# The residual add of the horizontal scan phase on GpSimd instead of VectorE

## What was changed

GpSimd gets a program of its own in this phase: for each chunk it waits for the rectification (`evac`) and does the add. VectorE's wait for `evac` and its add are gone; it waits for `added` and takes the statistics as before.

```diff
+            @block.gpsimd
+            def _(pool):
+                with pool.Fori(0, NB) as b:
+                    for k in range(NCH):
+                        pool.wait_ge(evac, b * NCH + k + 5)
+                        pool.tensor_tensor(y[:, k % 2, :], y[:, k % 2, :], x_in[:, k % 4, :], ALU.add).then_inc(added, 1)
+
             @block.vector
...
                 def add(b, k):
 
                     m = b * NCH + k
-                    dve.wait_ge(evac, m + 5)
-                    dve.tensor_tensor(y[:, k % 2, :], y[:, k % 2, :], x_in[:, k % 4, :], ALU.add).then_inc(added, 1)
                     dve.wait_ge(added, m + 1)
```

## What the kernel has to compute

```python
def _dir_scan(xT, w_seq):
    def step(prev, xs):
        xr, wr = xs
        new = jnp.maximum(wr * prev + xr, 0.0)
        return (new, new)
    _, outs = jax.lax.scan(step, xT[0], (xT[1:], w_seq))
    return jnp.concatenate([xT[:1], outs], axis=0)
...
ctx = jnp.concatenate([lc, rc, uc, dc], axis=1)
out = jnp.einsum('bkhw,ck->bchw', ctx, conv_w) + conv_b[None, :, None, None]
return jnp.maximum(out, 0.0)
...
x = x + _L1_conv_ref(_gn(x), L1_conv_weights, L1_conv_conv_w, L1_conv_conv_b)
x = x + _L2_conv_ref(_gn(x), ...)
```

## Where the time went without the edit

| what | value |
|---|---|
| time, median of 3 runs | 12415.67 us (12401.14 to 12509.2) |
| span of the profiled execution | 12400.6 us |
| PE (TensorE) busy | 10369.1 us, 84% |
| DVE (VectorE) busy | 9276.6 us, 75% |
| ACT (ScalarE) busy | 3372.6 us, 27% |
| POOL (GpSimd) busy | 122.9 us, 1% |
| DVE busy from 5000 to 7000 us, in the horizontal phase | 1952.62 of 2000 us |
| granted TensorE clock in that stretch | 0.93 of full speed |

### Its profile

The page is one execution under the profiler, slowest core; times in us unless marked ns, Lnnn a source line. Parts: engine busy times, 40 slices in busy tenths (PEclk is TensorE's granted clock), DMA queues, the critical chain, the costliest instruction groups (busy, mean ns, idle before and its releaser), DMA issues. The chain is left out here.

```text
span 12400.6 us, 119088 instructions
## 1 busy us (share of the span) xinstructions
PE 10369.1 (84%) x36250; PEld 4340.7 (35%) x36250; DVE 9276.6 (75%) x10612; ACT 3372.6 (27%) x2892; POOL 122.9 (1%) x149
## 2 busy tenths in 40 slices
PE   8778678888887888788888777777789999899999
PEld 4533233333332333333333322222234444344444
DVE  7567699999998999999999855555578788333333
ACT  4210044444443111112111111111145555111111
POOL 0011100000000000000000000000000000000000
PEclk9889899999998999999999899999999999999999
DMA  9599888888886544434344399999965555899998
GB/s 320 186 308 349 261 209 220 220 223 228 229 229 193 173 131 134 131 129 135 131 130 134 121 283 284 283 271 277 279 195 183 178 183 182 245 306 308 307 306 289
DMA packets 1665811, 2753.65 MB, mean 222 GB/s; under 512 B 707555, under 2 KB 1241126, under 8 KB 1607078
## 3 DMA queue, kind: packets, MB, share of 16 engines
q1 hardware_dynamic: 1455782, 2056.83, 58.4%
q10 hardware_dynamic: 173056, 549.52, 11.5%
q0 software_dynamic: 36608, 143.15, 3.1%
HBM read 1921.32 MB, written 827.86 MB: 222 GB/s over the span
## 5 line engine op out<-in xcount | busy, mean ns | idle before, releaser
L1189 PE MATMUL dw_ps<-dw_tile,dw_diag 128*32 128x510 f32 (+1 forms) x12288 | 1482.1, 633 | 465.5 <-DVE dw_tile L1147 324.3
L1477 PE MATMUL at_ps<-at_rows,at_w 128*128 128x512 f32 x4096 | 1760.9, 593 | 38.2 <-DMA at_rows<-maps 38.2
L712 PE MATMUL ve_ps<-ve_S,keep_w_dir 128*128 128x512 f32 x2048 | 1143.3, 642 | 493.0 <-DVE ve_S L698 488.8
L1147 DVE TENSOR_SCALAR dw_tile<-dw_tile,dw_mean_b 96x1024 f32<-96x1024 f32 x1024 | 700.7, 745 | 809.8 <-DMA dw_tile<-x 809.8
L687 DVE TENSOR_TENSOR_SCAN ho_S<-ho_gate,ho_xn 128x1024 f32<-128x1024 f32 x512 | 1141.4, 2271 | 92.7 <-ACT ho_xn L919 48.5
L687 DVE TENSOR_TENSOR_SCAN ve_S<-ve_gate,ve_xn 128x1024 f32<-128x1024 f32 x512 | 1145.4, 2279 | 70.0 <-ACT ve_xn L807 55.1
L1522 DVE TENSOR_TENSOR at_f_in<-at_a,at_f_in 128x2048 f32<-128x2048 f32 x128 | 293.4, 2292 | 1185.2 <-ACT at_a L1499 1185.2
L693 DVE TENSOR_TENSOR_SCAN ho_M<-ho_gate,ho_S 128x1024 f32<-128x1024 f32 x512 | 1145.3, 2279 | 6.0 <-DVE ho_S L690 5.3
L693 DVE TENSOR_TENSOR_SCAN ve_M<-ve_gate,ve_S 128x1024 f32<-128x1024 f32 x512 | 1145.3, 2279 | 0.1
L712 PE MATMUL ho_ps<-ho_S,keep_w_dir 128*128 128x512 f32 x2048 | 1145.0, 643 | 0.0
L1477 PEld LDWEIGHTS at_ps<-at_rows,at_w 128*128 128x128 f32 x4096 | 775.2, 189 | 1023.3 <-issue 1023.3
(11 more groups left out here) (160 smaller groups left out, 10799.2 us busy)
## 6 DMA issues: line engine op xcount, KB each, us to landing
dw_tile<-x SPq DMA_DIRECT2D x768, 512.0 KB, 16.0
ve_gate<-gates SPq DMA_DIRECT2D x518, 512.0 KB, 5.6
at_rows<-maps SPq DMA_DIRECT2D x1024, 131.0 KB, 8.8
sp_xin<-x SPq DMA_DIRECT2D x128, 1024.0 KB, 7.9
iv_xin<-x SPq DMA_DIRECT2D x128, 1024.0 KB, 13.4
x<-iv_xin POOLq DMA_DIRECT2D x128, 1024.0 KB, 9.0
ve_img<-x SPq DMA_DIRECT2D x64, 2048.0 KB
pb<-ve_img SPq DMA_DIRECT2D x64, 2048.0 KB, 11.2
```

The costliest lines, as they stand in the source:

```text
L712: nc.tensor.matmul(out, w_pos[:, first + d, :], S[:, d, e], start=(d == 0 and extra is None), stop=False)
L1147: last = dve.tensor_scalar(part, part, mean_b[:, u, j:j + 1], None, ALU.subtract)
L1189: last = nc.tensor.matmul(o[:, :, w0:w1], diag[:, u, 3 * j + dx, :], tile[:, k % 4, j, 2 * h:2 * h + 2, w0 + dx - 1:w1 + dx - 1], start=(i ...
L1477: last = nc.tensor.matmul(ps[:, k % 2, h, :].rearrange("p (r w) -> p r w", w=W), w[:, p, :], rows[:, k % 4, 2 * h:2 * h + 2, 2 * p:2 * p + ...
```

## On the chip

Run time went up by 1.3%.

The kernel after takes 12596.17 us (median of 4 runs, 12591.05 to 12602.63) against 12420.8 us before (4 runs). The ratio over all runs is 1.0134, 95% interval 1.01 to 1.0167 (that of the two medians is 1.0141). It is slower by 1.3%.

The account below looks back on a forecast made before the run. VectorE, with hardly any idle time in the horizontal phase, was the bound. Removing 1.23 us from 256 steps would save 314 us; with adds waiting for scans 84 us, taken as 60 us: 12,355 us, range 12,110 to 12,560 us.

Parts of the forecast that it names:

- VectorE is the limit of the phase: Horizontal phase: VectorE has no idle time to speak of; removing its 1.23 us add from 256 steps alone saves 314 us.
- The add and the scans exclude each other: Horizontal phase: GpSimd's two-input add may not run beside VectorE's two-input scans, so most of the 314 us is lost.
- GpSimd's add takes between 1.23 us and a scan's 2.27 us, and the sum took 2.27 us: Estimated length of GpSimd's add; in the step's sum it runs from 9.06 us to 11.33 us.
- The copies and the statistics cover the first 1.4 us of the add: After the last scan, VectorE's copies and statistics run under the add; a step takes 11.33 us instead of 11.66 us.
- The rectified chunk is ready about 7.9 us into the step, inside the last scan: Within an 11.66 us step, the add's input is ready at 7.9 us, so the add waits until 9.06 us.
- The imagined overlap: Copies and statistics run on VectorE during the add's first 1.4 us, saving 84 us over 256 steps, taken as 60 us.
- The case that ends slower: Add ahead of a scan pair, or lasting 3.5 us: step about 12.5 us, 12,635 us; slower by over 1%: 0.23.

## Review

### Why the prediction was wrong

The main cause of the outcome: the add on GpSimd does not run beside VectorE's scans and small copies, so VectorE gave up a 1.23 us add and stands still for 2.02 us per add instead (517.1 us of longer scans and copies over 256 steps, against 313.7 us of adds removed). With the add left out altogether, the kernel took 12095.51 us, against 12596.17 us with it on GpSimd and 12411.07 us with it on VectorE. An add thus costs 1.96 us on GpSimd and 1.23 us on VectorE, and the change lost 1.3%.

- **VectorE is the limit of the phase: right.** Without any add the time fell by 316 us, against the 314 us that the prediction had for the removed adds.
- **The add and the scans exclude each other: right.** A spare add on GpSimd, put into the kernel before and always done before its result was asked for, made that kernel 3.4% slower (12821.01 us), and stretched scans from 2.28 us to about 3.9 us. The Trainium skill, "SBUF — State Buffer", section "Who interferes with whom", says that a VectorE instruction with two SBUF inputs contends with a GpSimd instruction that reads SBUF, and not with one that only writes; this case's traces agree on both counts, since two spare memsets per step on GpSimd, which only write, left the scans at 2278 ns and the time at 12404.68 us.
- **GpSimd's add takes between 1.23 us and a scan's 2.27 us, and the sum took 2.27 us: nearly right.** It takes 2.34 us where it has not to wait, just above that. The Trainium skill, "GPSIMD Engine Reference", section "3.1 Elementwise — side-by-side cycle accounting", gives 4497 ns for 2,048 columns; half of that, 2.25 us, is an estimate for 1,024, and the trace's 2.34 us is 4% above it.
- **The copies and the statistics cover the first 1.4 us of the add: wrong, and this is the step that failed.** The prediction had the add start when the last scan ends, and the copies and statistics go on under it; this gave a step of 11.33 us instead of 11.66 us and a gain of 84 us. The copies stand between the scans and the statistics in VectorE's program, and they are held up as the scans are: a pair of copies took 2.31 us instead of 0.29 us with the add beside it. So the statistics only start when the add is over, and they cover nothing of it. In the whole trace not one of the 256 adds overlaps with statistics. The wait for the add's result is not what kept them apart: all but the last two statistics begin 8.8 us or more after the end of the add that they need. Without the covered 1.4 us a step loses the add's time in full and gains 1.23 us: with the 2.02 us that the add took of VectorE's time, 0.79 us more per step instead of 0.33 us less.
- **The rectified chunk is ready about 7.9 us into the step, inside the last scan: right for 97 of the 256 adds only.** No row of the prediction shows the 7.9 us, though it is near what that step gives: its mix ends at 5513.90 us, 6.58 us into it, and the rectification takes 1.11 us. In the trace after, 97 adds held up a small copy, 119 a scan of `S` and 30 one of `M`; the other 10 fell on the image ends. An add that is ready earlier than the last scan, or only in the next step, runs between two scans, where no statistics lie over it. Of 255 steps, 106 have no add in them (10.4 us in the median), 44 have one (12.9 us) and 105 have two (14.5 us).
- **The imagined overlap exists, but had to be arranged.** With the add started only after the copies, and the statistics taken one chunk later so that they need not wait for it, the kernel took 12384.0 us: by the ratio over all runs 0.33% under the kernel before (0.9967, 0.9943 to 0.9992), so about as fast with the add on GpSimd as with it on VectorE.
- **The case that ends slower was named, with too high a price.** It had an add ahead of a scan pair in every step, or one that lasts 3.5 us, 0.85 us more per step and 12,635 us; slower by over 1% had a chance of 0.23. The stage grew by 189.6 / 256 = 0.74 us per step.

### What to carry to other kernels

Before work goes from a saturated VectorE to GpSimd, look at what VectorE executes meanwhile: where these were scans with two tensor inputs in SBUF, the moved add still took 2.02 us of its 2.34 us out of VectorE's time, against the 1.23 us that it had taken on VectorE. Follow the program order from the moment at which GpSimd gets its turn: one short instruction that is held up too, here a copy of four columns, keeps everything behind it from overlapping. If the move is wanted, start the GpSimd instruction at the beginning of VectorE work that was seen to run beside it, here the statistics.

### What the runs showed of the hardware that was not expected

- A copy of 128 x 4 elements with one tensor input, 0.16 us by itself, was held up by GpSimd's add for about 2.1 us, and so were 8 of the 16 copies of the 128 x 2 aggregate (1.21 us in the mean instead of 0.17 us). Memsets of the same four columns, which 16 adds met in the run with the spare add, kept their 62 ns, and statistics with one tensor input, which 253 adds met when the add was started beside them, took 695 ns at most. No run here tells why the copies are held up, as they read one tensor only. The "SBUF — State Buffer" page of the Trainium skill, "Who interferes with whom", counts copies among the instructions that can take the shared port by a two-port mode; that this is the reason here was not tried.
- The recorded span of a GpSimd add holds its own waiting: 2.34 us at the least, 3.61 us in the median and 4.36 us at most in the kernel after, while VectorE lost 2.02 us per add.
- An add of a tile to itself took GpSimd 1.89 us at the least, against 2.34 us for two different tiles of the same size; a memset of it took 0.95 us.
